# Queries split into fp16 parts by head and turned by a DMA transpose; squares summed on ScalarE; norm weights moved to K

**Trace summary.** One profiled execution on the slowest core, in us unless ns is written; L12 is line 12 of the kernel. 1 busy time (PEld: TensorE's weight loads), 2 busy tenths in 40 slices (PEclk: granted clock), 3 DMA queues, 4 the chain that ended last, 5 costly groups with the idle time before them and its releaser, 6 DMA issues.

```text
span 521.0 us, 8810 instructions
## 1 busy us (share of the span) xinstructions
PE 470.3 (90%) x2245; PEld 216.3 (42%) x2245; DVE 419.4 (80%) x970; ACT 264.0 (51%) x562; POOL 251.3 (48%) x326
## 2 busy tenths in 40 slices
PE   4899999987899899989989998999999899966994
PEld 1355555543344344434434443443444344422451
DVE  5966664557788888888899888988888898898677
ACT  1344453355646654764575376458646654863210
POOL 6733332236453773566376446736553773555210
PEclk9999999988999999999999999999999999998898
DMA  8771020005566669576767757585666448545302
GB/s 273 290 249 75 0 81 0 2 1 117 125 138 127 137 111 179 102 159 113 148 118 142 163 101 152 110 161 116 146 142 120 81 90 171 102 81 101 66 17 82
DMA packets 148164, 61.07 MB, mean 117 GB/s; under 512 B 136816, under 2 KB 136944, under 8 KB 147504
## 3 DMA queue, kind: packets, MB, share of 16 engines
q1 hardware_dynamic: 148144, 60.84, 52.8%
HBM read 26.22 MB, written 1.05 MB: 52 GB/s over the span
## 4 chain that ended last, share of the span: by engine, by line
PE 46%; DVE 20%; POOL 14%; issue 14%; ACT 3%; POOLq 1%; DMA 1%; DVEq 1%; ACTq 0%; SPq 0%
PE o_proj L432 10%; POOL w_parts L1110 9%; PE scores L399 7%; DVE stage L918 6%; PE scores L297 6%; PE q_proj L386 6%; PE o_proj L297 4%; POOL stage L1165 4%; PE pv L297 3%; PE pv L415 3%; DVE ring L913 3%; DVE w_parts L746 2%; DVE acc L929 2%; PE q_turn L303 2%; PE q_proj L297 1%
## 5 line engine op out<-in xcount | busy, mean ns | idle before, releaser
L1165 POOL TENSOR_SCALAR stage<-ring,inv_total 128x512 f16<-128x512 f32 x128 | 88.5, 692 | 172.6 <-DVE inv_total L906 172.6
L652 ACT ACTIVATE ring<-ring,neg_max 128x512 f32<-128x512 f32 x128 | 92.3, 721 | 154.7 <-DVE neg_max L913 154.1
L918 DVE SCALAR_TENSOR_TENSOR stage<-ring,inv_total,stage 128x512 f16<-128x512 f32 x128 | 122.3, 956 | 4.2 <-POOL stage L1165 3.8
L913 DVE CUSTOM_DVE_ANT_0 ring<-scores,mask 128x512 f32<-128x512 f32 x128 | 88.0, 687 | 35.8 <-PE scores L399 33.1
L399 PE MATMUL scores<-kT,qT 128*128 (+1 forms) x384 | 104.2, 382 | 2.1 <-DVE normed L766 2.1
L432 PE MATMUL o_proj<-w_parts,attnT 128*128 128x512 f16 x384 | 93.3, 390 | 12.6 <-POOL w_parts L1110 6.6
L415 PE MATMUL pv<-ctx_mem,vals 128*128 128x512 f16 x384 | 93.0, 379 | 0.0
L386 PE MATMUL q_proj<-w_parts,xT 128*128 128x512 f16 x348 | 83.6, 382 | 10.3 <-POOL w_parts L1110 10.2
L1110 POOL TENSOR_TENSOR w_parts<-stage,w_parts 128x512 f16<-128x512 f32 (+1 forms) x68 | 85.4, 1266 | 0.6 <-issue 0.5
L432 PEld LDWEIGHTS o_proj<-w_parts,attnT 128*128 128x128 f16 x384 | 37.1, 100 | 64.0 <-POOL w_parts L1110 12.7
L415 PEld LDWEIGHTS pv<-ctx_mem,vals 128*128 (+1 forms) x384 | 37.6, 98 | 45.1
(11 more groups left out here) (93 smaller groups left out, 501.5 us busy)
## 6 DMA issues: line engine op xcount, KB each, us to landing
stage<-in_wo SPq DMA_DIRECT2D x28, 256.0 KB, 3.7
stage<-in_wq SPq DMA_DIRECT2D x24, 256.0 KB, 3.3
stage<-in_wk SPq DMA_DIRECT2D x8, 256.0 KB, 5.9
stage<-in_wq SPq DMA_DIRECT2D x2, 1024.0 KB, 8.5
ctx_mem<-stage SPq DMA_TRANSPOSE x128, 3.1
stage<-in_wv SPq DMA_DIRECT2D x4, 256.0 KB, 6.1
ring<-in_wv SPq DMA_DIRECT2D x4, 256.0 KB, 7.0
acc<-in_x SPq DMA_DIRECT2D x1, 1024.0 KB, 10.2
```

The lines of the kernel that those rows point to most:

```text
L652: nc.scalar.activation(ring[:, h], ring[:, h], ACT.Exp, bias=neg_max[:, h:h + 1], scale=-1.0, accum_out=total[:, h:h + 1]).then_inc(exp_re ...
L913: nc.vector.tensor_tensor_reduce(ring[:, h], S[h][:], mask[:, tt % QB], 1.0 / S_SCALE, BIG, ALU.add, ALU.min, neg_max[:, h:h + 1]).then_in ...
L918: nc.vector.scalar_tensor_tensor(probs[:, h, LO], ring[:, h], inv_total[:, h:h + 1], probs[:, h, HI], ALU.mult, ALU.subtract).then_inc(p_l ...
L1165: nc.gpsimd.tensor_scalar(probs[:, h, HI], ring[:, h], inv_total[:, h:h + 1], 1.0, ALU.mult, ALU.mult).then_inc(p_hi, 1)
```

**Starting point.**

| | before |
|---|---|
| time, median of 3 runs | 521.21 us (518.89 to 521.45) |
| profiled execution, its own time / span | 522.81 / 521.0 us |
| PE (TensorE matmul) busy | 470.3 us (90%) |
| DVE (VectorE) busy | 419.4 us (80%) |
| ACT (ScalarE) busy | 264.0 us (51%) |
| POOL (GpSimd) busy | 251.3 us (48%) |
| DMA queue, share of 16 engines | 52.8% |
| one middle group (276 to 322.8 us): PE / DVE / ACT / POOL busy, DMA share | 44.12 / 41.20 / 27.51 / 25.66 us, 0.67 |

**Computes.**

```python
B, Q, KV = 1*2, 256, 512          # x is (2, 256, 512), ctx is (2, 512, 512)
h = layernorm(x)
q = (h @ wq.T)   -> 32 heads of 128;  q = rmsnorm(q, q_norm_w)
k = (ctx @ wk.T) -> 8 heads of 128;   k = rmsnorm(k, k_norm_w)
v = (ctx @ wv.T) -> 8 heads of 128
scores = q @ k.T / sqrt(128) + mask   # 4 query heads share one K/V head
out = softmax(scores) @ v
x = x + out @ wo.T
x = x + clustered_ffn(layernorm(x))   # dense product, kept where a cluster is hit
```

**Change tried.** The Q projection now alternates between two PSUM banks. ScalarE squares each head by itself and sums the squares with the same instruction, so VectorE's sum is gone; the inverse root is scaled so that it carries Q's fp16 scale. ScalarE writes the high part straight from the projection, head by head with the root as scale, one unit later; VectorE writes the low part the same way, and no longer the normed fp32 tile. One DMA transpose turns both parts of the tile into `qT`, in place of four TensorE transposes and the two splits behind them. The product of the two norm weights is applied when K is split. GpSimd's inverse root moves from head 2 to head 3. The three tiles of Q that the first stage makes are still turned on TensorE.

```diff
+        q_parts = normed[:].bitcast(F16).rearrange("p b (s n) -> p b s n", s=2)
+        Q_BANK = (QP, QTB)
# SyncE
+            def turn_q(v, tt, side):
+                split = held(sp, v + 1)
+                sp.wait_ge(ctx1_loaded, 16)
+                sp.wait_ge(q_lo, split)
+                sp.dma_start_transpose(qT_runs[:, tt], q_parts[:, side].rearrange("p s n -> p (s n)")
+                                       ).then_inc(q_landed[tt], 16)
                         turn_probs(R * u + h, u, tt, h)
+                        if h == 1 and turns_q:
+                            turn_q(u + 2, (tt + 2) % TT, tt % 2)
# TensorE
             def q_proj(v, tt, new_weights):
-                pe.wait_ge(q_normed, v)
+                pe.wait_ge(q_lo, 3 if isinstance(v, int) and v == 3 else v - 1)
-                    pe.wait_ge(q_lo, u + 1)
+                    if first_group and tt < 3:
+                        pe.wait_ge(q_lo, u + 1)
+                    else:
+                        pe.wait_ge(q_landed[tt], q_landings(g, tt))
-                        if h == 0 and turns_q:
-                            pe.wait_ge(q_normed, v)
-                            pe.wait_ge(q_lo, v - 1)
-                            turn(QTB, normed[:, tt % 2]).then_inc(qT_done, 1)
# ScalarE
-                                     TR[half][:], ACT.Copy, scale=K_SCALE).then_inc(k_hi, 1)
+                                     TR[half][:], ACT.Copy, scale=qk_w[:, 3:4]).then_inc(k_hi, 1)
             def q_square(v, bank, side):
                 act.wait_ge(q_proj_done, v + 1)
-                if past(v, 2):
-                    act.wait_ge(q_ss, v - 1)
-                nc.scalar.activation(squares[:, side], bank[:], ACT.Square).then_inc(q_sq, 1)
-            def q_part(v, tt, bank):
-                act.wait_ge(qT_done, v + 1)
-                if past(v, TT):
-                    act.wait_ge(scores_done, R * (v - TT) + R)
-                nc.scalar.activation(qT[:, HI, tt], bank[:], ACT.Copy, scale=qk_w[:, 3:4]).then_inc(q_hi, 1)
+                if past(v, 5):
+                    act.wait_ge(q_eps, v - 1)
+                for h in range(R):
+                    last = nc.scalar.activation(squares[:, side, h * HEAD:(h + 1) * HEAD], bank[:, h * HEAD:(h + 1) * HEAD],
+                                                ACT.Square, accum_out=ss[:, side, h:h + 1])
+                last.then_inc(q_ss, 1)
+            def q_high(v, g, tt, bank, side):
+                act.wait_ge(q_rms, v + 1)
+                if past(v, 5):
+                    act.wait_ge(q_landed[tt], q_landings(g, tt))
+                for h in range(R):
+                    last = nc.scalar.activation(q_parts[:, side, HI, h * HEAD:(h + 1) * HEAD], bank[:, h * HEAD:(h + 1) * HEAD],
+                                                ACT.Copy, scale=rms[:, side, h:h + 1])
+                last.then_inc(q_hi, 1)
-                        if h == 1 and turns_q:
-                            q_part(v - 1, (tt + 2) % TT, QTB)
+                        if h == 0 and turns_q:
+                            q_high(v - 1, g, tt, Q_BANK[tt % 2], tt % 2)
# VectorE
-            def q_sum(v, side):
-                sum_squares(side, q_sq, v + 1, q_ss, q_eps, v - 1 if past(v, 2) else None)
-            def q_norm(v, side, bank):
-                dve.wait_ge(q_rms, v + 1)
-                if past(v, 2):
-                    dve.wait_ge(qT_done, v - 1)
-                scale_rows(side, bank, normed[:, side]).then_inc(q_normed, 1)
-            def q_low(v, tt, bank):
+            def q_low(v, bank, side):
                 dve.wait_ge(q_hi, v + 1)
-                low_part(qT[:, LO, tt], bank[:], qk_w[:, 3:4], qT[:, HI, tt]).then_inc(q_lo, 1)
+                for h in range(R):
+                    last = low_part(q_parts[:, side, LO, h * HEAD:(h + 1) * HEAD], bank[:, h * HEAD:(h + 1) * HEAD],
+                                    rms[:, side, h:h + 1], q_parts[:, side, HI, h * HEAD:(h + 1) * HEAD])
+                last.then_inc(q_lo, 1)
-                        if h == 2 and has_v:
-                            q_sum(v, (tt + 1) % 2)
-                        if h == 3 and has_v:
-                            q_norm(v, (tt + 1) % 2, QP)
# GpSimd
-                        if h == 2 and has_v:
+                        if h == 3 and has_v:
                             inv_rms((tt + 1) % 2, q_ss, q_eps, q_rms, v)
```

More of the change, by code:

```diff
@@ L99, in build @@
         WF, WO, LAST_WO = 0, 1, 2
-        qT = sb("qT", [P, 2, TT, N], F16)
+        qT = sb("qT", [P, TT, 2, N], F16)
+        qT_runs = qT[:].rearrange("p t s (h q) -> p t (s h) q", h=R)
         ctx_mem = sb("ctx_mem", [P, 2 * T * C * P], F16)
@@ L191, in build @@
         q_normed, q_hi, q_lo = sem("q_normed"), sem("q_hi"), sem("q_lo")
+        q_landed = [sem(f"q_landed{tt}") for tt in range(TT)]
         scores_done, max_ready, exp_ready = sem("scores_done"), sem("max_ready"), sem("exp_ready")
@@ L208, in landings, with q_landings @@
             return 16 * (2 * g + tt // 2 + 1)
+        def q_landings(g, tt):
+            return 16 * (g + 1 if tt == 3 else g)
         block = ctx.enter_context(nc.Block())
@@ L225, in _ @@
             load_weights(stage[:, WK0], wk_d[0], wk_loaded[0])
+            sp.dma_start(qk_w[:, 0:1], qw_d).then_inc(norm_w_loaded, 16)
+            sp.dma_start(qk_w[:, 1:2], kw_d).then_inc(norm_w_loaded, 16)
             load_weights(stage[:, WV0], wv_d[0], wv_loaded[0])
@@ L235, in _ @@
             sp.dma_start(stage[:, CTX], ctx_d[1].rearrange("p t n -> p (t n)")).then_inc(ctx1_loaded, 16)
-            sp.dma_start(qk_w[:, 0:1], qw_d).then_inc(norm_w_loaded, 16)
-            sp.dma_start(qk_w[:, 1:2], kw_d).then_inc(norm_w_loaded, 16)
             sp.dma_start(mask[:], mask_d.rearrange("t p n -> p t n")).then_inc(mask_loaded, 16)
@@ L266, in load_o_part, with group @@
                              wo_d[ds(g + 1, 1), :, k].rearrange("a p n -> p (a n)")).then_inc(wo_loaded, 16)
-            def group(g, first_group=False, q_loads=True, o_loads=True):
+            def turn_q(v, tt, side):
[4 more added lines that the diff above has]
+                                       ).then_inc(q_landed[tt], 16)
+            def group(g, first_group=False, q_loads=True, o_loads=True, last_group=False):
                 for tt in range(TT):
                     u = TT * g + tt
+                    turns_q = past(u, 1) and (not last_group or tt <= 1)
                     for h in range(R):
@@ L283, in _ @@
             group(G - 2, q_loads=False)
-            group(G - 1, q_loads=False, o_loads=False)
+            group(G - 1, q_loads=False, o_loads=False, last_group=True)
             for tt in range(TT):
@@ L385, in q_proj @@
                     for n, (a, b) in enumerate(PASSES):
-                        last = nc.tensor.matmul(QP[:], xT[:, a, c, tt * P:(tt + 1) * P], w_parts[:, WQ, b, c],
+                        last = nc.tensor.matmul(Q_BANK[(tt % 2)][:], xT[:, a, c, tt * P:(tt + 1) * P], w_parts[:, WQ, b, c],
                                                 start=(c == 0 and n == 0), stop=(c == C - 1 and n == 2))
@@ L398, in scores @@
                 for n, (a, s) in enumerate(PASSES):
-                    last = nc.tensor.matmul(S[h][:], qT[:, a, tt, h * P:(h + 1) * P],
+                    last = nc.tensor.matmul(S[h][:], qT[:, tt, a, h * P:(h + 1) * P],
                                             kT[:, s, b * TB:(b + 1) * TB, ds(g, 1), :].rearrange("p t o k -> p t (o k)"),
@@ L441, in group @@
                     has_v = not last_group or tt == 0
-                    turns_q = past(u, 1) and (not last_group or tt <= 1)
                     prev = (g, tt - 1) if tt >= 1 else (g - 1, TT - 1)
                     prev2 = (g, tt - 2) if tt >= 2 else (g - 1, tt + 2)
-                    pe.wait_ge(q_lo, u + 1)
+                    if first_group and tt < 3:
+                        pe.wait_ge(q_lo, u + 1)
+                    else:
+                        pe.wait_ge(q_landed[tt], q_landings(g, tt))
                     for h in range(R):
@@ L483, in logits @@
                     pe.wait_ge(cen_lo, 1)
-                    pe.wait_ge(q_normed, UNITS)
+                    pe.wait_ge(q_lo, UNITS)
                 elif L_BANK[tt] is QP:
@@ L581, in _ @@
             k_square(0, 1)
+            act.wait_ge(qk_w_ready, 1)
             k_part(0, 0)
@@ L607, in _ @@
             nc.scalar.activation(mask[:], mask[:], ACT.Copy, scale=-S_SCALE).then_inc(mask_ready, 1)
-            act.wait_ge(qk_w_ready, 1)
             def first_q_square(v):
@@ L615, in first_q_part @@
                 act.wait_ge(qT_done, v + 1)
-                nc.scalar.activation(qT[:, HI, ds(v, 1)].rearrange("p o n -> p (o n)"), QTB[:], ACT.Copy,
-                                     scale=qk_w[:, 3:4]).then_inc(q_hi, 1)
+                nc.scalar.activation(qT[:, ds(v, 1), HI].rearrange("p o n -> p (o n)"), QTB[:], ACT.Copy,
+                                     scale=Q_SCALE * HEAD ** 0.5).then_inc(q_hi, 1)
```

(26 more changed lines are left out.)

**Forecast.** TensorE was taken to limit units 2 and 3 of a group, splitting the next Q weights units 0 and 1. Terms -1.4 - 0.7 + 1.2 gave -0.9 us a group, -7 us for eight: 514 us, range 504 to 524.

**Effect.** Run time went up by 8.3%.

The changed kernel takes 565.64 us (median of 4 runs, 560.08 to 569.26) against 521.14 us before: 1.083 times the time, 95% interval 1.074 to 1.092. It is slower by 44.5 us, and the forecast was 514 us. The ratio goes by fast runs, as all ratios here do: the run of 569.26 us, with the lowest granted clock of the four (0.952), is left out of it. The profiled execution took 560.08 us, the fastest of the four, and its span is 557.9 us.

A forecast was written before the change was run, and what follows sets the result against it.

The forecast's parts named there:

- the sum: Per group: -1.4 us turns, -0.7 us VectorE, +1.2 us ScalarE, together -0.9 us, or -7 us for eight groups.
- The way to the other side: Longer ScalarE work delays Q and output weights about 2 us a group: +0.7 us a group, 527 us; slower given 0.16.
- DMA: Q transposes have more than a unit to land; the DMA engines, at 0.67, have room.
- The size of the gain: The net saving forecast: -0.9 us a group, -7 us for eight groups.
- three turns (1.4 us): Three of four TensorE turns lie between one weight wait and the next exponential, saving 1.4 us a group.
- 0.7 us of VectorE's: With the normed tile gone, VectorE reaches that exponential's mask about 0.7 us sooner.
- 1.2 was forecast: ScalarE's added work in unit 0 puts about 1.2 us on the weight chain in each group.
- the 0.35 estimated: On ScalarE, one head's square with its sum was estimated at 0.35 us, four of them needed.
- The 0.26 for a high part: On ScalarE, one head's high part of Q was estimated at 0.26 us, four of them needed.
- The 29 turns: Removing 29 turns from TensorE would give 13 us if TensorE set the pace everywhere.

**Why the prediction was wrong.**

**The step that failed: the sum counted work and took the new order for free.** The forecast added up what each engine gains or loses and came to 0.9 us less in a group of 46.8 us; a group took 51.7 us. It had no term for the two moves of order in the change: the inverse root of Q goes from head 2 to head 3 on GpSimd, and Q's high part, which needs that root, stands on ScalarE ahead of the attention's high part. Each engine works its program in order, so a late root holds up what doesn't need it. In each unit of the changed kernel ScalarE stood 1.1 us for the root (30.2 us in 28 units), the attention's high part came behind that, VectorE waited 62.9 us for it where it had waited 3.2, and TensorE 28.2 us for its low part where it had waited 2.1.

**The main cause is the late root, and this was shown.** With the root alone put back to head 2 the kernel took 530.16 us in place of 565.64, 35.5 of the 44.5 us lost. With the attention's high part also put ahead of Q's it took 521.72 us, 1.0005 times the kernel before (0.998 to 1.003): the two moves account for the whole slowdown. Their costs overlap: the attention's high part put first gives back 22.5 us while the root is late, and 8.4 us when it is not. The root has two paths. With the attention's high part first but the root still at head 3 the kernel took 543.15 us: TensorE no longer waited for the attention, but 38.6 us for the next weights (26.9 us with the root at head 2), whose low parts GpSimd makes behind the root.

The Trainium skill says, in "PSUM — Partial Sum Buffer", section "Engine vs sequencer instructions", that the queues of ScalarE, VectorE and GpSimd are strictly first in, first out. The trace agrees: the attention's high part, its input ready at about 306.5 us, started at 309.60 us, behind Q's high part, which the root released at 308.5.

**The way to the other side** was named as ScalarE's longer work delaying the weights, 527 us. The direction was that of the result; the mechanism was not. All of that work is in the kernel with the order put right, which took 521.72 us; there the stretch of a group in which it lies was 0.48 us longer, where that way needed about 2 us.

**DMA: right.** The forecast said that the transposes have time to land and that the DMA engines have room. In the changed kernel Q's landed 3.2 us after they were issued, and TensorE waited for none. 29 more transposes in the kernel before, with the DMA engines busy 77.9% of a group, left it at 521.32 us, 0.9988 times (0.997 to 1.001).

**The size of the gain: wrong too.** Even with the order put right the forecast's -0.9 us a group was -0.07 us. From one start of the last pass of the Q projection with new weights to the next (from 271.72 us before, from 269.21 us with the order put right), in us:

| to | before | order put right |
|---|---|---|
| last pass of the output projection with new weights | 15.32 | 15.31 |
| first exponential of unit 0 | 16.05 | 15.51 |
| GpSimd's high part of head 2 | 7.06 | 7.54 |
| last pass of the Q projection with new weights | 8.39 | 8.39 |
| the group | 46.82 | 46.75 |

The forecast put three turns (1.4 us) and 0.7 us of VectorE's on the stretch up to the first exponential. But the output weights lie in it, a second meeting of TensorE with GpSimd's splitting: the turn ahead of it was waited away, and behind it 0.54 us were left, where two turns and VectorE's part make 1.6. TensorE had the two turns: it reached its next Q projection 0.98 us sooner; why the exponential came only 0.54 us sooner was not tried. The added work on ScalarE and VectorE cost 0.48 us by these rows, where 1.2 was forecast: a square with its sum starts every 0.25 us, not the 0.35 estimated. The 0.26 for a high part was met by luck: one by itself lasts 0.37 us, and only because four in a row overlap does one start every 0.25 us, which the forecast did not name. The rest is GpSimd's solid work, 8.39 us in both. TensorE, sooner done, waits longer: 4.3 us a group for weights in place of 2.7.

That this is where the turns went was tried: with TensorE's wait for the weights taken away in six groups (it goes on with old weights there), the kernel before took 510.24 us and the one with the order put right 504.51 us. So the change is worth 5.7 us where the weights don't hold TensorE up, and nothing where they do. The 29 turns, 0.45 us each, make 13 us. By the waits, part of the rest goes to the attention's low part, for which TensorE waits 13.5 us with the order put right and 6.0 in the other, and to the probabilities' transposes, 5.0 us and none; that was read from the traces and not tried.

**What to carry to other kernels.**

When a change moves an instruction on an in-order engine, price the move by itself: ask when its input comes in the new place, and what stands behind it that doesn't need it. Here one line of order cost 35.5 us, while the kernel with all of the added work and the order put right took the time of before. And before counting what a faster engine saves, find every point at which it meets the engine that sets the pace; time saved ahead of such a point is waited away there.

**What was not expected of the hardware.**

The first instruction of the root, on 128x4 elements, took 0.19 us before and 0.61 us on the mean of a group of the changed kernel. In one unit it took 0.75 us, from 306.62 to 307.37 us, beside VectorE's low part of the probabilities, 306.57 to 307.32 us. The Trainium skill, "SBUF — State Buffer", section "Who interferes with whom", says that a VectorE instruction with two SBUF inputs contends with a GpSimd instruction that reads SBUF. The trace agrees: that VectorE instruction reads two large tiles in SBUF, GpSimd's ended 0.05 us behind it, and with both edits of order it took 0.19 us again. So the new place added up to 0.56 us to the root's lateness.

TensorE's granted clock fell behind one of the new waits. Windows of the changed kernel (length, busy us of PE, PEld, DVE, ACT and POOL, granted clock, DMA share, GB/s):

```profile
331.00:334.30 3.30, 0.44 (x3) 0.00 (x0) 2.00 (x7) 1.87 (x7) 3.13 (x5) 1.00 0.73 163
334.30:339.00 4.70, 3.98 (x11) 1.11 (x12) 3.03 (x8) 3.34 (x8) 3.63 (x5) 0.64 0.43 109
```

After 2.95 us without a matmul, at the Q weights, the granted clock was 0.64 on the mean of the next 4.7 us, so partly at the lower of its two levels (1.2 and 2.4 GHz), and three passes of the Q projection took 1.46 us in place of 0.82. In the middle group of the kernel before it was 1.00 throughout. Over the span the mean granted clock was 0.972 against 0.984 before, so this adds to the loss, but it comes behind the waits: with the attention's high part alone moved ahead of Q's the mean was lower still, 0.959, and the kernel 22.5 us faster.
